# Softmax division moved behind the value sum, results sent early and memsets between scatters, in an attention and mixture-of-experts kernel

## The chip, the cores and the metric

The kernel runs on one core of a Trainium2 chip. The metric is the device time of one execution in microseconds, the median of several runs. The core's engines work side by side and meet at semaphores: TensorE (PE; its weight loads are listed as PEld), VectorE (DVE), ScalarE (ACT), GpSimd (POOL) and SyncE (SP), which only issues DMAs. GpSimd issues the indirect DMAs that scatter rows.

## The reference, cut to what matters

For 16 blocks of 128 tokens by 128 features, each token attends over the 16 heads of its own context token (the softmax runs over 16 keys, not over tokens), and then passes through two of eight experts.

```python
Q_ = Qr @ Wq + bq; K_ = Kr @ Wk + bk; V_ = Vr @ Wv + bv        # (B, L, 16, 64)
scores = jnp.einsum('blhk,blgk->blhg', Q_, K_) / jnp.sqrt(64)
attn = jax.nn.softmax(scores, axis=-1)                          # over g: 16 keys
x = x + jnp.einsum('blhg,blgv->blhv', attn, V_).reshape(B, L, H * D_V) @ Wo + bo
probs = jax.nn.softmax(layernorm(x) @ router_w)                 # 8 experts
gate, index = jax.lax.top_k(probs, 2)
v, y = xn @ (wv * sv)[index], gelu(xn @ (w * s)[index])
x = x + sum over the two experts of gate * ((v * y) @ (w1 * s1)[index])
```

## The kernel before

There are 16 tiles of 128 tokens, in 4 groups of 4. Every engine has its program written out by hand; the order of the lines is the order of the work on that engine, and engines wait for each other by semaphores.

**Attention.** A steady step, numbered by the tile t whose product it makes, works on several tiles at once: `tile_at(g, j, lag)` gives tile t - lag, and `group_at(g, j, lag)` gives a group of four in one step of four (lags NORM 6, LOGITS 7, PLACES 8). VectorE multiplies projected queries by keys (qk, line 1298), TensorE sums them by 16 transposes into PSUM (line 1018), ScalarE copies the sums (line 737) and TensorE turns them back (line 1037). VectorE takes the maximum over keys and subtracts it (lines 1327, 1331), ScalarE takes the exponential (line 824), VectorE sums over keys, takes the reciprocal and multiplies (`normalise`, lines 1345 to 1349). The weighted values pv are made by GpSimd for the first 11 keys and by VectorE for the other 5 (`values`, line 365; POOL_KEYS = 11); VectorE makes all 16 keys for tiles 14 and 15 (POOL_TILES = NT - 2). TensorE sums pv over the keys by 16 transposes into zT (`value_sum`, line 1065), ScalarE copies zT (line 792), and TensorE multiplies it by the output projection and adds bias and x (`output_sum`, lines 1073 to 1076). ScalarE reads the result and its mean and squares (`residual`, line 797).

**Routing.** For each group GpSimd takes the second layernorm's inverse root (`second_rstd`, line 591), ScalarE normalises, TensorE turns the rows (`second_turn`) and multiplies by the router (`router_product`, line 1093), VectorE picks two experts (`choices`, from line 1367), TensorE ranks the tokens (`places`, line 1102) and VectorE turns ranks into row numbers (`positions`, from line 1400). GpSimd scatters the group's rows into a DRAM table sorted by expert (`scatters`, line 629): eight indirect DMAs per group. For groups 0 and 1 they are issued in the steady steps, GpSimd's last step issuing six of group 1; those of groups 2 and 3 follow.

**Feed-forward.** When VectorE has made the early table (line 1435 on) and groups 0 and 1 have landed (`landed`, line 372), SyncE loads the first 9 of 39 sorted tiles (line 469); 8 more follow group 2, and the last 22 follow group 3 and the late table (line 1504). Per tile TensorE turns the rows (line 1130), makes gate and value products (line 1146) and the down product (line 1165); VectorE scales gate weights (line 1516), multiplies (line 1525) and scales the result (line 1534); GpSimd scatters it (line 689) for the first 36 tiles, after all scatters of group 3. For three late tiles GpSimd also works out which tokens own rows (`owners`, lines 673 to 680). At the end SyncE loads pairs of results in five chunks and VectorE adds them to x.

## Time and profile before

| | us |
|---|---|
| median of 3 runs | 239.21 (238.76 to 240.2) |
| the profiled execution's own time | 238.55 |
| its span, first to last instruction | 236.8 |
| TensorE matmuls busy | 220.7 (93%) |
| VectorE busy | 183.4 (77%) |
| GpSimd busy | 147.6 (62%) |
| ScalarE busy | 130.7 (55%) |

[...] The stages in the span: set-up to about 13 us, attention to about 118, feed-forward to about 232, the last additions to the end. [...]

### The profile page before, as it was taken

The numbers are of one execution on the slowest core, as the hardware profiler recorded it, in microseconds if no ns is written. First come the engines' busy times: TensorE is split into PE (matmuls) and PEld (weight loads), VectorE is DVE, ScalarE is ACT, GpSimd is POOL, SyncE is SP. The second block draws the span as 40 slices with busy tenths as digits, with TensorE's granted clock in tenths as the row PEclk, the third lists the DMA queues.
The fourth block names the chain that finished last, engine by engine and source line by source line (L and its number), as shares of the span: only waits on it lengthen the run. The fifth ranks groups of instructions, "written<-read, shape, count | busy, mean of one in ns | idle before, by whom it ended". The sixth has DMA issues, their size and how long they took to land.

```text
span 236.8 us, 6269 instructions
## 1 busy us (share of the span) xinstructions
PE 220.7 (93%) x1855; PEld 210.6 (89%) x1855; DVE 183.4 (77%) x437; ACT 130.7 (55%) x361; POOL 147.6 (62%) x165
## 2 busy tenths in 40 slices
PE   7997999999799979799799999999999999999995
PEld 6895889999698969698699998988999999999994
DVE  2799979988989998999965866777666655766784
ACT  2414655774976587465587765444555545555430
POOL 6968445663489868997875365766555333697130
PEclk9999999999999999999999999999999999999999
DMA  3989999999920000001231032112333200001826
GB/s 113 300 176 347 392 278 369 376 377 381 376 68 14 25 11 34 25 11 45 60 93 37 23 91 70 59 33 68 94 94 100 82 22 26 22 24 26 264 73 200
DMA packets 25954, 31.25 MB, mean 132 GB/s; under 512 B 2572, under 2 KB 17328, under 8 KB 25794
## 3 DMA queue, kind: packets, MB, share of 16 engines
q1 hardware_dynamic: 20380, 24.63, 33.3%
q0 software_dynamic: 2432, 4.77, 6.3%
q10 hardware_dynamic: 3110, 1.47, 2.2%
q8 instruction: 16, 0.26, 0.5%
q14 instruction: 16, 0.13, 0.2%
HBM read 16.26 MB, written 14.85 MB: 131 GB/s over the span
## 4 chain that ended last, share of the span: by engine, by line
PE 53%; DVE 18%; POOL 10%; issue 9%; DMA 5%; DVEq 3%; ACT 2%; SPq 0%; POOLq 0%; ACTq 0%
PE bank L1146 22%; PE bank L1165 11%; POOL routed L629 6%; PE bank L1018 5%; PE bank L1065 5%; DVE qk L1298 4%; PE bank L952 3%; POOL pv L365 2%; DMA pv<-expert_out 2%; PE bank L1130 1%; DVE g_tile L1516 1%; DVEq L1513 1%; PE bank L1073 1%; DVE pv L365 1%; PE bank L1027 1%
## 5 line engine op out<-in xcount | busy, mean ns | idle before, releaser
L689 POOL DMA_INDIRECT expert_out<-yo,xs x36 | 37.8, 1050 | 33.8 <-DVE yo L1534 17.9
L365 POOL TENSOR_TENSOR pv<-probs,ctx_sb 128x1408 f32<-128x1408 f32 x14 | 40.1, 2867 | 21.1 <-DVE probs L1349 21.1
L629 POOL DMA_INDIRECT routed<-rows,pos x32 | 36.1, 1127 | 16.4 <-DMA routed<-rows,pos 7.4
L1146 PE MATMUL bank<-xsT,g_tile 128*128 128x128 f32 x312 | 42.0, 278 | 1.4 <-DVE g_tile L1516 1.3
L1165 PE MATMUL bank<-w_sb,hid 128*128 x312 | 41.5, 276 | 0.1
L1146 PE MATMUL bank<-xsT,v_tile 128*128 128x128 f32 x312 | 41.2, 275 | 0.0
L1146 PEld LDWEIGHTS bank<-xsT,g_tile 128*128 128x128 f32 x312 | 37.9, 192 | 2.9 <-DVE g_tile L1516 2.5
L1516 DVE TENSOR_TENSOR g_tile<-g_sb,g_scale 128x512 f32 x39 | 27.0, 695 | 16.6 <-issue 9.5
L1165 PEld LDWEIGHTS bank<-w_sb,hid 128*128 128x128 f32 x312 | 38.0, 192 | 0.4 <-issue 0.4
L1146 PEld LDWEIGHTS bank<-xsT,v_tile 128*128 128x128 f32 x312 | 38.0, 192 | 0.0
L1298 DVE TENSOR_TENSOR qk<-bank,ctx_ig 128x2048 f32<-128x2048 f32 x16 | 36.5, 2285 | 1.8 <-ACT ctx_ig L715 1.5
L882 ACT ACTIVATE act_sb<-bank 128x512 f32<-128x512 f32 x39 | 23.3, 597 | 24.6 <-PE bank L1146 24.6
L1525 DVE TENSOR_TENSOR hid<-bank,act_sb 128x512 f32<-128x512 f32 x39 | 26.9, 691 | 9.2 <-PE bank L1146 6.9
L1065 PE MATMUL bank<-ident,pv 128*128 128x128 f32 x256 | 31.0, 274 | 1.3 <-DVE pv L365 0.7
L1018 PE MATMUL bank<-ident,qk 128*128 128x128 f32 x256 | 30.6, 273 | 1.4 <-DVE qk L1298 1.4
L870 ACT COPY v_tile<-v_sb 128x512 f32 x39 | 24.1, 619 | 13.6 <-PE bank L1146 11.6
L1065 PEld LDWEIGHTS bank<-ident,pv 128*128 128x128 f32 x256 | 28.7, 142 | 2.9 <-DVE pv L365 1.1
L1018 PEld LDWEIGHTS bank<-ident,qk 128*128 128x128 f32 x256 | 28.4, 141 | 1.8 <-issue 1.8
L1534 DVE SCALAR_TENSOR_TENSOR yo<-bank,xs,wo_sb 128x128 f32<-128x128 f32 x39 | 13.6, 349 | 9.6 <-PE bank L1165 9.0
L365 DVE TENSOR_TENSOR pv<-probs,ctx_sb 128x640 f32<-128x640 f32 (+2 forms) x17 | 20.2, 1196 | 0.0
L875 ACT COPY xsT<-bank 128x128 f32<-128x128 f32 x39 | 10.3, 264 | 10.7 <-PE bank L1130 10.4
L1073 PE MATMUL bank<-o_proj,zT 128*128 128x128 f32 x32 | 7.7, 323 | 6.0 <-ACT zT L792 5.1
(197 smaller groups left out, 324.8 us busy)
## 6 DMA issues: line engine op xcount, KB each, us to landing
routed<-pad_rows SPq DMA_DIRECT2D x4, 2080.0 KB, 20.0
xs<-routed SPq DMA_DIRECT2D x39, 65.0 KB, 1.9
g_sb<-in_L_ffn_w_dram SPq DMA_DIRECT2D x1, 2048.0 KB, 12.0
g_scale<-in_L_ffn_s_dram SPq DMA_DIRECT2D x1, 2048.0 KB, 16.6
v_sb<-in_L_ffn_wv_dram SPq DMA_DIRECT2D x1, 2048.0 KB, 28.2
pv<-expert_out SPq DMA_DIRECT2D x3, 512.0 KB, 4.9
x_sb<-in_x_dram SPq DMA_DIRECT2D x4, 256.0 KB, 5.9
ctx_sb<-in_ctx_dram SPq DMA_DIRECT2D x4, 256.0 KB, 6.2
```

What stands on the lines that cost most here:

```text
L365: return eng.tensor_tensor(pv[:, b, g0:g1, :, :], probs[:, b, :, g0:g1].rearrange("p h g -> p g h").unsqueeze(3).to_broadcast([P, many, H, ...
L629: pool.indirect_dma_start(out=routed[:, :], out_offset=bass.IndirectOffsetOnAxis(ap=pos[:, m % TOP, m // TOP:m // TOP + 1], axis=0), in_=r ...
L689: pool.indirect_dma_start(out=expert_out[:, :], out_offset=bass.IndirectOffsetOnAxis(ap=xs_i[:, t % XB, P:P + 1], axis=0), in_=yo[:, t % X ...
L870: nc.scalar.copy(v_tile[:, c % 2, :], v_sb[:, bass.ds(at, F)]).then_inc(v_tile_ready, 1)
L882: nc.scalar.activation(act_sb[:, c % 2, :], bank[1 + c % 2][:, :], ACT.Gelu_apprx_tanh).then_inc(act_ready, 1)
L1018: mm = nc.tensor.matmul(part, qk[:, b, i, c * P:(c + 1) * P], ident[:, :], start=(i == 0), stop=(i == HD - 1), is_transpose=True)
L1065: mm = nc.tensor.matmul(bank[4][:, 0:P], pv[:, t % 2, key, :, :].rearrange("p h i -> p (h i)"), ident[:, :], start=(key == 0), stop=(key = ...
L1146: mm = nc.tensor.matmul(psum[:, n * P:n * P + P], weights[:, c % 2, n * P:n * P + P], xsT[:, c % 2, :], start=True, stop=True)
L1165: mm = nc.tensor.matmul(y_bank(t, c)[:, 0:P], hid[:, c % 2, n * P:n * P + P], w1_sb[:, bass.ds(y_at + n * P, P)], start=(n == 0), stop=(n ...
L1298: v.tensor_tensor(qk[:, b, :, :].rearrange("p i (h g) -> p i h g", h=H), q_bank(b)[:, 0:P].rearrange("p (i h) -> p i h", i=HD).unsqueeze(3 ...
L1516: v.tensor_tensor(g_tile[:, c % 2, :], g_sb[:, bass.ds(at, F)], g_scale[:, bass.ds(at, F)], ALU.mult).then_inc(g_tile_ready, 1)
L1525: v.tensor_tensor(hid[:, c % 2, :], bank[3 + c % 2][:, :], act_sb[:, c % 2, :], ALU.mult).then_inc(hid_ready, 1)
```

## The change

In attention the exponentials are used as they are. `normalise` is gone; GpSimd and VectorE make pv from unscaled exponentials, VectorE's share first and GpSimd's after it (new wait on pv_dve). One step later `sums` takes the sum over keys and a reciprocal that is written eight times per head (128 columns, head by feature, instead of 16), TensorE turns it (`inv_psum`), ScalarE copies it (`inverse_turned`), and VectorE multiplies zT by it while it moves zT from PSUM (`z_scaled`), where ScalarE copied zT before. `output_sum` now works on tile t - 3 and stands ahead of the second score product; `value_sum` stands behind it. Router product, choices, places and positions move within their steps, places and positions one step later. POOL_TILES becomes NT - 1, so that GpSimd also takes its 11 keys of tile 14. ScalarE's 32 scalings of w1 are spread over seven steps instead of five.

In the feed-forward the scatters of group 3 stand behind the first three result scatters (SOONER = 3). After each scatter of group 3 and after each of the first 27 result scatters GpSimd writes zeros over a tile that is no longer used (`pause`, 512 columns).

```diff
@@ constants
+SOONER = 3
-        rowinv = sb("rowinv", [P, 2, H])
+        rowinv = sb("rowinv", [P, 2, H, HD])
+        invT = sb("invT", [P, 2, P])
-        SHARES = {3: 4, 6: 8, 7: 6, 10: 8, 11: 6}
+        SHARES = {3: 4, 4: 4, 6: 6, 7: 4, 8: 4, 10: 6, 11: 4}
-        POOL_TILES = NT - 2
+        POOL_TILES = NT - 1
@@ gpsimd, step
-                    if a := group_at(g, j, NORM):
-                        second_rstd(a[0])
                     a = tile_at(g, j, 1)
                     if a and a[0] < POOL_TILES:
...
-                        pool.wait_ge(p_normed, t + 1)
+                        pool.wait_ge(p_ready, t + 1)
+                        pool.wait_ge(pv_dve, t + 1)
...
                         values(pool, t, b, 0, POOL_KEYS).then_inc(pv_pool, 1)
+                    if a := group_at(g, j, NORM):
+                        second_rstd(a[0])
@@ gpsimd, scatters and results
+                        if n == NG - 1:
+                            pause()
+                def pause():
+                    if pauses[0]:
+                        pool.wait_ge(paused, pauses[0])
+                    else:
+                        pool.wait_ge(p_ready, NT)
+                    pauses[0] += 1
+                    pool.memset(shifted[:, :, :, :], 0.0).then_inc(paused, 1)
...
-                scatters(NG - 1, 0, G * TOP)
...
                 for t in range(SENT):
+                    if t == SOONER:
+                        scatters(NG - 1, 0, G * TOP)
...
+                    if t < OWNERS:
+                        pause()
@@ scalar
-                def z_turned(t):
...
-                    nc.scalar.copy(zT[:, t % 2, :], bank[4][:, 0:P]).then_inc(zT_ready, 1)
+                def inverse_turned(t):
+                    act.wait_ge(inv_psum, t + 1)
...
+                    nc.scalar.copy(invT[:, t % 2, :], bank[0][:, P:2 * P]).then_inc(invT_ready, 1)
@@ tensor, step (after the 16 transposes of tile t)
-                    if a := group_at(g, j, LOGITS):
-                        second_turn(a[0])
+                    if a := group_at(g, j, PLACES + 1):
+                        places(a[0])
+                    if a := tile_at(g, j, 3):
+                        output_sum(a[0])
+                    if a := group_at(g, j, PLACES):
+                        router_product(a[0])
...
-                    if a := group_at(g, j, PLACES):
-                        places(a[0])
-                    if a := tile_at(g, j, 2):
-                        value_sum(a[0])
...
+                    if a := tile_at(g, j, 2):
+                        value_sum(a[0])
                     if a := group_at(g, j, LOGITS):
-                        router_product(a[0])
-                    if a := tile_at(g, j, 2):
-                        output_sum(a[0])
+                        second_turn(a[0])
@@ tensor, value_sum
+                    pe.wait_ge(inv_ready, t + 1)
...
+                    nc.tensor.transpose(bank[0][:, P:2 * P], rowinv[:, t % 2, :, :].rearrange("p h i -> p (h i)"),
+                                        ident[:, :]).then_inc(inv_psum, 1)
@@ vector, step (after qk of tile t)
+                    if a := tile_at(g, j, 3):
+                        z_scaled(a[0])
                     if a := tile_at(g, j, 1):
...
                         maximum(a[0])
...
+                    if a := group_at(g, j, PLACES + 1):
+                        positions(a[0])
+                    if a := tile_at(g, j, 2):
+                        sums(a[0])
+                    if a := tile_at(g, j, 1):
+                        value_share(a[0], first_key(a[0]))
                     if a := group_at(g, j, PLACES):
                         choices(a[0])
-                    if a := tile_at(g, j, 2):
-                        value_share(a[0])
-                    if a := tile_at(g, j, 1):
-                        normalise(a[0])
-                    if a := group_at(g, j, PLACES):
-                        positions(a[0])
@@ vector
-                    v.reciprocal(rowinv[:, b, :], rowsum[:, b, :]).then_inc(inv_ready, 1)
-                    dve.wait_ge(inv_ready, t + 1)
-                    v.tensor_tensor(probs[:, b, :, :], probs[:, b, :, :],
-                                    rowinv[:, b, :].unsqueeze(2).to_broadcast([P, H, H]), ALU.mult).then_inc(p_normed, 1)
+                    v.reciprocal(rowinv[:, b, :, :], rowsum[:, b, :].unsqueeze(2).to_broadcast([P, H, HD])).then_inc(inv_ready, 1)
+                def z_scaled(t):
...
+                    dve.wait_ge(zT_psum, t + 1)
+                    dve.wait_ge(invT_ready, t + 1)
...
+                    v.tensor_tensor(zT[:, t % 2, :], bank[4][:, 0:P], invT[:, t % 2, :], ALU.mult).then_inc(zT_ready, 1)
@@ vector, after the steady steps
-                value_share(NT - 2, 0)
                 maximum(NT - 1)
+                z_scaled(NT - 3)
+                sums(NT - 2)
+                early_table()
                 choices(NG - 2)
-                normalise(NT - 1)
-                early_table()
-                positions(NG - 2)
+                sums(NT - 1)
+                z_scaled(NT - 2)
                 value_share(NT - 1, 0, H // 2)
                 value_share(NT - 1, H // 2)
+                positions(NG - 2)
                 gate_weights(0, 0)
+                z_scaled(NT - 1)
```

## Rows read from the trace of the kernel before

**Rows 1.** The page's chain that ended last: share of the span by engine.

```profile
PE 53%; DVE 18%; POOL 10%; issue 9%; DMA 5%; DVEq 3%; ACT 2%; SPq 0%; POOLq 0%; ACTq 0%
```

**Rows 2.** Chain of waits in order of time, hand-over: start us, us, what.

```profile
111.07 2.31 DMA routed<-rows,pos
...
116.79 0.33 PE bank L1130
```

**Rows 3.** Timeline, TensorE weight loads, quiet step: start, us, engine, line, operation [idle before].

```profile
44.73 1.78 PEld L1018 LDWEIGHTS bank<-ident,qk 128*128 128x128 f32 x16
...
49.28 0.30 PEld L1073 LDWEIGHTS bank<-o_proj,zT 128*128 128x128 f32 x2 [0.37 <-ACT zT L792]
...
50.17 1.78 PEld L1018 LDWEIGHTS bank<-ident,qk 128*128 128x128 f32 x16
```

**Rows 4.** Timeline of VectorE in one quiet attention step.

```profile
25.13 2.28 DVE L1298 TENSOR_TENSOR qk<-bank,ctx_ig 128x2048 f32<-128x2048 f32 x1
27.33 0.42 DVE L1327 TENSOR_REDUCE neg_max<-bank 128x16 f32<-128x256 f32 x1
...
28.12 0.81 DVE L365 TENSOR_TENSOR pv<-probs,ctx_sb 128x640 f32<-128x640 f32 x1
28.85 0.41 DVE L1345 TENSOR_REDUCE rowsum<-probs 128x16 f32<-128x256 f32 x1
29.30 0.25 DVE L1347 RECIPROCAL rowinv<-rowsum 128x16 f32<-128x16 f32 x1
29.58 0.42 DVE L1349 TENSOR_TENSOR probs<-probs,rowinv 128x256 f32<-128x256 f32 x1
31.50 2.29 DVE L1298 TENSOR_TENSOR qk<-bank,ctx_ig 128x2048 f32<-128x2048 f32 x1 [1.49 <-ACT ctx_ig L715]
```

**Rows 5.** Groups of instructions by line and form: busy us, mean ns, idle before.

```profile
L1347 DVE RECIPROCAL rowinv<-rowsum 128x16 f32<-128x16 f32 x16 | 4.0, 253 | 0.5
...
L1285 DVE COPY o_proj<-bank 128x128 f32<-128x128 f32 x1 | 0.3, 269 | 0.0
...
L1405 DVE RECIPROCAL bank<-bank 128x4 f32<-128x4 f32 x4 | 0.8, 188 | 0.0
```

**Rows 6.** Timeline of GpSimd at the end of attention.

```profile
98.96 2.85 POOL L365 TENSOR_TENSOR pv<-probs,ctx_sb 128x1408 f32<-128x1408 f32 x1
101.98 1.46 POOL L629 DMA_INDIRECT routed<-rows,pos  x1 [0.17 <-issue]
103.74 3.00 POOL L629 DMA_INDIRECT routed<-rows,pos  x1 [0.30 <-issue]
107.04 0.97 POOL L629 DMA_INDIRECT routed<-rows,pos  x1 [0.31 <-issue]
```

**Rows 7.** Timeline of VectorE at the end of attention.

```profile
99.48 3.01 DVE L365 TENSOR_TENSOR pv<-probs,ctx_sb 128x640 f32<-128x640 f32 x1
...
103.60 2.29 DVE L365 TENSOR_TENSOR pv<-probs,ctx_sb 128x2048 f32<-128x2048 f32 x1
...
106.61 0.17 DVE L1367 MAX8 top<-bank 128x8 f32<-128x8 f32 x1
...
108.76 0.41 DVE L1345 TENSOR_REDUCE rowsum<-probs 128x16 f32<-128x256 f32 x1
...
112.22 0.20 DVE L1400 TENSOR_REDUCE bank<-r 128x4 f32<-128x32 f32 x1
...
113.05 2.36 DVE L365 TENSOR_TENSOR pv<-probs,ctx_sb 128x1024 f32<-128x1024 f32 x2
```

**Rows 8.** Timeline of GpSimd in the feed-forward.

```profile
136.70 0.97 POOL L629 DMA_INDIRECT routed<-rows,pos  x1 [2.92 <-ACT rows L816]
...
203.57 0.97 POOL L689 DMA_INDIRECT expert_out<-yo,xs  x1 [1.47 <-DVE yo L1534]
```

**Rows 9.** Groups of instructions by line: a memset of GpSimd in the set-up.

```profile
L556 POOL MEMSET pad_rows<- 128x520 f32 x1 | 0.5, 531 | 0.1
```

**Rows 10.** Waits of SyncE's queue: who waited for whom, us, times, longest.

```profile
SPq L468 <- DVE row_off L1504: 12.2, 1, 12.2
```

68 lines of the change are left out of this document (41 added, 27 removed).

## The prediction

> **What bounds the kernel now.** I read the page first, for its chain by engine, then the chain of waits in order of time, then the timelines of TensorE, VectorE and GpSimd, one step of attention at a time. The chain runs over TensorE, VectorE and GpSimd together [rows 1], so one share names no bound; each stage has its own. The feed-forward stage, from 118 us on, is paced by TensorE, and the change leaves its per-tile work alone. It begins when the rows of token group 1 are in DRAM: the last of their eight scatters is issued at 111.07 and lands 2.31 later, at 113.38, and TensorE turns the first loaded tile at 116.79 [rows 2]. Whatever moves that scatter moves the rest.
>
> In a quiet attention step TensorE repeats after 50.17 - 44.73 = 5.44 us, of which 0.37 is a wait for ScalarE's copy of zT; 16 transposes take 1.78, so 0.11 each [rows 3]. VectorE's pace from start to start is 2.20 for the product qk, 0.79 for maximum and shift, 0.73 for its share of pv, 0.45 for rowsum, 0.28 for the reciprocal and 0.34 for the normalising (a row's 0.42 less the 0.08 by which neighbours overlap, as 0.81 against 0.73): 4.79 together, 0.65 under TensorE [rows 4]. VectorE also loses time to GpSimd: its pv share took 3.01 instead of 0.81 at 99.48, ending 0.68 after GpSimd's own pv, which ran from 98.96 to 101.81 [rows 4, 6, 7].
>
> **The change part by part, TensorE.** The zT wait goes, since output_sum now uses a value from the step before: -0.37. One transpose of the reciprocals is added: +0.11. A quiet step needs 5.18.
>
> **VectorE.** The normalising goes. z_scaled comes, 128 columns from PSUM, like the copy of 0.27 [rows 5], a pace of 0.19. The reciprocal grows from 16 to 128 columns, which no row shows. Below: if a column cost what a copied one does (1.05 ns, from 640 columns in 0.81 and 2048 in 2.29 [rows 4, 7]), 0.25 + 112 x 1.05 ns = 0.37. From the reciprocal's own two rows, 4 columns in 188 ns and 16 in 253, a column costs 5.4 ns: 0.86. Above: with the fixed part of those same pv rows, 0.14, a column costs (253 - 140) / 16 = 7.1 ns: 1.05. I take 0.95, between the two that use the reciprocal's own rows. The step is 2.20 + 0.19 + 0.79 + 0.45 + 0.87 + 0.73 = 5.23, and VectorE, not TensorE, sets it. GpSimd's pv now waits for VectorE's share of the same tile, so it runs under qk, z_scaled and maximum, and the blocked pv shares go.
>
> **ScalarE.** It copies invT where it copied zT, 128 columns each, and keeps its 32 scalings of w1 in other steps: nothing, covered by its own idle time (2% of the chain [rows 1]); without the cover one copy of 0.27 per step [rows 5].
>
> **Routing steps.** Twice in the steady steps a group is routed. choices (2.15, 108.76 - 106.61 [rows 7]) now closes the step and needs the router's logits, which TensorE has only after this step's qk, 16 transposes, 5 matmuls of output_sum and 8 of the router: 1.78 + 0.55 + 0.88 + 0.1 = 3.3 after qk. VectorE is there at 3.03: a wait of 0.25. One step on, positions (0.83, 113.05 - 112.22 [rows 7]) stands right behind maximum, 0.98 after qk, and needs places, which stands behind the 16 transposes: 1.78 + 0.44 + 0.1 = 2.3, a wait of 1.3. In that step sums and the pv share queue behind it, and the next qk behind them. The two steps take 5.23 + 0.25 + 2.15 = 7.63 and 5.23 + 1.3 + 0.83 = 7.36.
>
> **Sum up to the last step.** The product of tile 4 waited 1.49 for a copy of ScalarE and began at 31.50 [rows 4]; without the zT wait ahead of it I put it at 31.0 (bounds 30.0 and 31.5). Four quiet steps: 51.9. One group of four steps (7.63 + 7.36 + 2 x 5.23 = 25.45): 77.4. Two routing steps, 92.4, and two quiet ones: VectorE ends its share of tile 14 at 102.8, where before it was done normalising that tile at 103.60 [rows 7]. All of the attention rewrite brings 0.8.
>
> **GpSimd at the hand-over.** Before, GpSimd's last pv was tile 13's, and six scatters followed at 101.98, the second 1.76 after the first [rows 6]; from 107.04 to 111.07 they came 1.34 apart, one of them slow, so I take 1.3. Now POOL_TILES = NT - 1 puts tile 14's pv (2.85) ahead of them, and it waits for VectorE's share: 102.9 to 105.75, first scatter at 105.9, second 107.7, sixth 112.9. That is 1.8 later than 111.07, though the second no longer loses 2.0 (3.00 against 0.97, ending 0.85 after VectorE's two-input pv of tile 14 [rows 6, 7]). VectorE's whole pv of tile 15 (2.36) comes after maximum 0.79, z_scaled of tile 13 (behind value_sum of tile 13, which ends near 104.75), sums 1.32, the early table 2.39 (112.22 - 108.76 less the old normalising chain, 1.07), choices 2.15, sums 1.32 and z_scaled: it starts at 112.3, and the sixth scatter meets it. Blocked as its forerunner was, it ends at 114.7 + 0.85 = 115.5 and lands 1.34 later (2.31 - 0.97), at 116.85: 3.5 later than 113.38. [...] The row of 3.00 speaks for the block, and I keep it. VectorE's own way to the first gate weights is then shorter than the scatter's, so nothing else is late.
>
> **Results sent early and memsets.** Three results go out while GpSimd idled 2.92 for ScalarE's rows [rows 8]; nobody waits for them. The last group's eight scatters end later by eight memsets (0.53 for 520 columns [rows 9]); SyncE waits 12.2 for the late table anyway [rows 10], which is the cover. From 136.70 to 203.57 GpSimd did 8 + 27 scatters in 66.9 [rows 8]. After: 32 with memset at 0.97 + 0.17 + 0.55 = 1.69 each, 54, fits; at 1.46 a scatter, as the one right behind pv [rows 6], 2.18 each, 70, it would be 3 late. I take 0, keep 0 to 3.
>
> Sum on the profiled execution: 238.55 + 3.5 = 242.0. The median of the runs lies 0.66 above that execution: **242.7**.
>
> **Rivals.** *No measurable change.* The sixth scatter escapes the block (+1.8), or the reciprocal costs 0.37: TensorE then sets the quiet steps at 5.18, the routing steps take 7.7 and 6.85, since they wait for TensorE and not for the reciprocal, and VectorE ends at 101.5, which gives +0.5 free and +2.2 blocked. 239.7 to 241.4. For it: the scatter and pv start within 0.6 of each other; against it: both rows of the reciprocal.
>
> *Faster: TensorE keeps the pace through routing.* VectorE runs so far ahead that choices and positions cost TensorE only its own matmuls, 1.8 per group: 31.0 + 12 x 5.18 + 3.6 = 96.8, six scatters by 106.9, -4.2, so 235.0 (236.7 with the block). It decides where VectorE's four steps, 4 x (4.28 + reciprocal) + 2.98, stay under TensorE's 22.5: at a reciprocal under 0.6. Against it: both waits hang on the qk that VectorE itself has just written.
>
> *Dearer.* The reciprocal costs 1.05: 12 x 0.1 = +1.2, 243.9; with the memsets late as well up to 246.9. [...] The trace shows 7.1 ns a column at most.
>
> **How the numbers follow.** Forecast (241.3 to 244.5) 0.42; no measurable change 0.27; dearer (243.9 to 247) 0.19; faster 0.12. A measurement of this kernel tells about 1% from no change, 236.8 to 241.6. Slower is 0.42 + 0.19 = 0.61, same 0.27, faster 0.12. The range of 8 in 10 leaves out the faster rival and the far end of the dear one: 238.0 to 246.5.
>
> **What would show it.** A reciprocal of 128 columns near 0.95 and quiet steps near 5.2 with VectorE never waiting; positions with 1.3 of idle before it; GpSimd's pv 15 times, the sixth scatter of group 1 at 113, over 2 long beside VectorE's 1024-column pv; the first tile of the feed-forward turned near 120.3 (before 116.79); from there to the end as many us as before. I am wrong if the reciprocal is under 0.6 with routing steps under 6.5, or if the last scatter of group 1 starts before 111.

## Result and profile after

The changed kernel takes 253.45 us (median of 10 runs, 252.11 to 255.03), beside 239.63 for the kernel before in the same rounds (238.76 to 240.85): ratio 1.057, 95% interval 1.053 to 1.061. A second set of runs of the same changed kernel, further down, gave 1.051 [1.047, 1.056]. So it is slower, as forecast, but by 13.8 us, not by the 3.5 that were forecast, and outside the range. The profiled execution took 254.61 us with a span of 252.9, against 238.55 and 236.8 before. Times further down are medians over all executions of a kernel, while the ratios leave out executions more than 1.5% above the fastest of their kernel, of which six kernels have one.

Two rows of the page of the changed kernel; the first answers to [rows 1]. Its shares add up to 66% only, against 100% before, so a third of the span is in no step of the chain that it shows; the two can't be compared share by share. The second is the granted clock of TensorE in 40 slices, in tenths, which is 9 (90% or more) in all slices of the kernel before; its mean over the span is 0.973, and 1.000 before.

```profile
PE 36%; DVE 14%; issue 6%; POOL 3%; DVEq 3%; DMA 2%; ACT 2%; ACTq 0%; POOLq 0%; SPq 0%
...
PEclk9979999999799997999799999999999999999999
```

The 16.1 us between the two spans fall into five stretches, cut at rows that both traces have: the product qk of tile 4, that of tile 15, and the first and the last result tile yo.

| stretch | before | after | more |
|---|---|---|---|
| start to qk of tile 4 | 31.50 | 31.91 | 0.4 |
| qk of tile 4 to qk of tile 15 | 64.68 | 75.43 | 10.75 |
| qk of tile 15 to first yo | 26.68 | 29.60 | 2.9 |
| first yo to last yo | 109.75 | 111.57 | 1.8 |
| last yo to end | 4.19 | 4.39 | 0.2 |

The quiet steps came out as worked out. Timeline of VectorE in one of them (start, us, engine, line, operation); it answers to [rows 4]:

```profile
37.26 2.28 DVE L1329 TENSOR_TENSOR qk<-bank,ctx_ig 128x2048 f32<-128x2048 f32 x1
39.45 0.28 DVE L1393 TENSOR_TENSOR zT<-bank,invT 128x128 f32<-128x128 f32 x1
39.65 0.42 DVE L1360 TENSOR_REDUCE neg_max<-bank 128x16 f32<-128x256 f32 x1
40.10 0.42 DVE L1364 TENSOR_TENSOR shifted<-bank,neg_max 128x256 f32<-128x256 f32 x1
40.44 0.41 DVE L1378 TENSOR_REDUCE rowsum<-probs 128x16 f32<-128x256 f32 x1
40.88 0.95 DVE L1382 RECIPROCAL rowinv<-rowsum 128x128 f32<-128x128 f32 x1
41.75 0.76 DVE L372 TENSOR_TENSOR pv<-probs,ctx_sb 128x640 f32<-128x640 f32 x1
42.43 2.28 DVE L1329 TENSOR_TENSOR qk<-bank,ctx_ig 128x2048 f32<-128x2048 f32 x1
```

The reciprocal takes 0.95, the step 42.43 - 37.26 = 5.17, and no row waits. The other quiet steps take 5.17 to 5.35, but for tile 7's (5.73), in which z_scaled waits 0.46 for TensorE's value_sum. The steps that route a group are the ones that grew. VectorE in the pair of tiles 8 and 9 and, behind the "...", in that of tiles 12 and 13 (in brackets the idle time before a row, and what ended it):

```profile
56.63 0.29 DVE L1393 TENSOR_TENSOR zT<-bank,invT 128x128 f32<-128x128 f32 x1 [0.91 <-PE bank L1092]
60.50 0.17 DVE L1410 MAX8 top<-bank 128x8 f32<-128x8 f32 x1 [0.80 <-issue]
62.81 2.27 DVE L1329 TENSOR_TENSOR qk<-bank,ctx_ig 128x2048 f32<-128x2048 f32 x1
69.39 0.20 DVE L1443 TENSOR_REDUCE bank<-r 128x4 f32<-128x32 f32 x1 [3.32 <-PE bank L1130]
72.19 2.28 DVE L1329 TENSOR_TENSOR qk<-bank,ctx_ig 128x2048 f32<-128x2048 f32 x1
...
86.19 0.29 DVE L1393 TENSOR_TENSOR zT<-bank,invT 128x128 f32<-128x128 f32 x1 [1.26 <-PE bank L1092]
91.98 1.13 DVE L1430 TENSOR_TENSOR_SCAN runs<-keep,picked 128x40 f32<-128x40 f32 x1
99.24 0.20 DVE L1443 TENSOR_REDUCE bank<-r 128x4 f32<-128x32 f32 x1 [2.87 <-PE bank L1130]
```

The step with choices (MAX8 is its first instruction) takes 9.37 and 10.47, the step with positions (L1443) 9.38 and 8.93. That is 38.15 for the four, where the prediction had 2 x (7.63 + 7.36) = 29.98.

In the choices steps the question is when the logits are there. These rows show the step's qk on VectorE, then TensorE's 16 transposes of the scores and the eight matmuls of the router, in both steps:

```profile
53.44 2.28 DVE L1329 TENSOR_TENSOR qk<-bank,ctx_ig 128x2048 f32<-128x2048 f32 x1
57.20 1.91 PE L1040 MATMUL bank<-ident,qk 128*128 128x128 f32 x16
59.50 0.96 PE L1120 MATMUL bank<-router,xn2T 128*128 128x8 f32 x8
...
82.64 2.28 DVE L1329 TENSOR_TENSOR qk<-bank,ctx_ig 128x2048 f32<-128x2048 f32 x1
86.75 1.91 PE L1040 MATMUL bank<-ident,qk 128*128 128x128 f32 x16
89.06 0.96 PE L1120 MATMUL bank<-router,xn2T 128*128 128x8 f32 x8
```

The product qk ends at 55.72 and 84.92. TensorE begins the scores only 1.48 and 1.83 later, and the router's last matmul ends 4.74 and 5.10 behind qk, where the prediction had 3.3. Choices starts 0.04 after it both times. The view names "issue" for that wait and not the router, so this link is read from the times.

In front of positions VectorE waits 3.32 and 2.87 for places, not 1.3. TensorE in the first of these waits, and the windows around it (busy time of TensorE, weight loads, VectorE, ScalarE, GpSimd, granted clock, DMA):

```profile
65.24 0.33 PE L1028 MATMUL bank<-ident,xn 128*128 128x128 f32 x1 [1.65 <-ACT xn L805]
65.41 3.50 PE L1040 MATMUL bank<-ident,qk 128*128 128x128 f32 x16
...
64.00:66.00 2.00, 0.76 (x5) 0.76 (x6) 1.97 (x4) 1.19 (x4) 0.00 (x0) 0.88 1.06 375
66.00:68.00 2.00, 2.00 (x11) 2.00 (x10) 0.07 (x1) 0.42 (x1) 0.00 (x0) 0.50 0.56 183
```

TensorE idles 1.65, and then 16 transposes that take 1.91 at a granted clock of 1.00 take 3.50: the granted clock is at 0.50 from 66 to 68 us, half of that. The same happens behind the last step, where the clock is at 0.50 from 124 to 126 us. TensorE there, up to the first turned tile of the feed-forward stage; the last two rows are GpSimd's first and sixth scatter (they answer to [rows 2, 6]):

```profile
122.29 0.42 PE L1129 MATMUL bank<-picked,before 128*128 128x32 f32 x2 [2.23 <-DVE runs L1430]
123.83 0.80 PE L1100 MATMUL bank<-o_proj,zT 128*128 128x128 f32 x2 [0.91 <-DVE zT L1393]
125.06 3.08 PE L974 MATMUL bank<-ident 128*128 128x128 f32 x18
128.09 1.91 PE L1092 MATMUL bank<-ident,pv 128*128 128x128 f32 x16
129.98 0.31 PE L1159 MATMUL bank<-ident,xs 128*128 128x128 f32 x1
...
115.75 1.07 POOL L637 DMA_INDIRECT routed<-rows,pos  x1 [0.16 <-issue]
122.28 0.97 POOL L637 DMA_INDIRECT routed<-rows,pos  x1 [0.30 <-issue]
```

From the start of the sixth scatter to the first turned tile it is 7.70; before, 116.79 - 111.07 = 5.72 [rows 2].

### The profile page after: what moved, and what is told of

Same layout as the page of the kernel before. It is cut to its first block, busy times and chain, and to the rows that moved or that the text cites. A ratio compares the mean times of both kernels' runs of the same rounds, so it can differ in the third digit from the quotient of the medians.

```text
span 252.9 us, 6391 instructions
## 1 busy us (share of the span) xinstructions
PE 230.7 (91%) x1871; PEld 219.2 (87%) x1871; DVE 186.2 (74%) x438; ACT 131.0 (52%) x360; POOL 166.0 (66%) x201
## 4 chain that ended last, share of the span: by engine, by line
PE 36%; DVE 14%; issue 6%; POOL 3%; DVEq 3%; DMA 2%; ACT 2%; ACTq 0%; POOLq 0%; SPq 0%
PE bank L1175 19%; PE bank L1194 10%; DVE qk L1329 3%; PE bank L1040 2%; POOL routed L637 2%; PE bank L1092 2%; DMA pv<-expert_out 2%; DVEq L1556 1%; PE bank L974 1%; DVEq L1575 1%; DVE g_tile L1559 1%; PE bank L1159 1%; DMA expert_out<-yo,xs 1%; ACT xn L854 1%; DVE yo L1577 1%
## 5 line engine op out<-in xcount | busy, mean ns | idle before, releaser
L372 POOL TENSOR_TENSOR pv<-probs,ctx_sb 128x1408 f32<-128x1408 f32 x15 | 43.1, 2872 | 32.7 <-DVE pv L372 31.4
L711 POOL DMA_INDIRECT expert_out<-yo,xs x36 | 36.0, 1001 | 23.0 <-DVE yo L1577 11.7
L637 POOL DMA_INDIRECT routed<-rows,pos x32 | 34.2, 1069 | 14.9 <-issue 7.8
L1040 PE MATMUL bank<-ident,qk 128*128 128x128 f32 x256 | 34.9, 296 | 1.4 <-DVE qk L1329 1.4
L1040 PEld LDWEIGHTS bank<-ident,qk 128*128 128x128 f32 x256 | 31.6, 153 | 2.7 <-issue 2.7
L1092 PE MATMUL bank<-ident,pv 128*128 128x128 f32 x256 | 30.7, 273 | 2.4 <-ACT x_sb L818 2.4
L1092 PEld LDWEIGHTS bank<-ident,pv 128*128 128x128 f32 x256 | 28.1, 141 | 3.3 <-issue 3.3
L654 POOL MEMSET shifted<- 128x512 f32 x35 | 19.1, 546 | 0.0
L845 ACT ACTIVATE probs<-shifted 128x256 f32<-128x256 f32 x16 | 6.7, 417 | 19.7 <-DVE shifted L1364 19.7
L757 ACT COPY scoresT<-bank 128x256 f32<-128x256 f32 x16 | 6.0, 372 | 19.8 <-PE bank L1040 19.8
```

What stands on the lines that cost most here:

```text
L372: return eng.tensor_tensor(pv[:, b, g0:g1, :, :], probs[:, b, :, g0:g1].rearrange("p h g -> p g h").unsqueeze(3).to_broadcast([P, many, H, ...
L637: pool.indirect_dma_start(out=routed[:, :], out_offset=bass.IndirectOffsetOnAxis(ap=pos[:, m % TOP, m // TOP:m // TOP + 1], axis=0), in_=r ...
L711: pool.indirect_dma_start(out=expert_out[:, :], out_offset=bass.IndirectOffsetOnAxis(ap=xs_i[:, t % XB, P:P + 1], axis=0), in_=yo[:, t % X ...
L1040: mm = nc.tensor.matmul(part, qk[:, b, i, c * P:(c + 1) * P], ident[:, :], start=(i == 0), stop=(i == HD - 1), is_transpose=True)
L1092: mm = nc.tensor.matmul(bank[4][:, 0:P], pv[:, t % 2, key, :, :].rearrange("p h i -> p (h i)"), ident[:, :], start=(key == 0), stop=(key = ...
```

## The experiments

**Theories.** A: the new order of the routing steps makes VectorE and TensorE wait for each other, and the half clock, seen behind TensorE's idle gap of 1.65 and after that of 2.23, adds to it. B: the wide reciprocal costs it, by filling VectorE. C: ScalarE's order (xn behind two row copies, 1.13 together, and six scalings of w1; the residual behind normed) idles TensorE. D: GpSimd's pv of tile 14 ahead of six scatters. E: the order behind the last step. F: the memsets and the early results. All ratios are against the kernel before on the same chip; the changed kernel itself stands at 1.057 and 1.051, so single edits between 1.047 and 1.058 can't be told from it. "Pairs" are the lengths of the choices and positions steps of tiles 8, 9 and of tiles 12, 13 in the profiled execution, and "tail" is the time from qk of tile 15 to the first yo. These come from one execution of each kernel, and the executions of one kernel differ by 3 us and more.

| kernel | ratio [95%] | pair 8, 9 | pair 12, 13 | qk of tile 15 | tail |
|---|---|---|---|---|---|
| changed | 1.057 [1.053, 1.061] | 9.37 + 9.38 | 10.47 + 8.93 | 107.34 | 29.60 |
| changed, again | 1.051 [1.047, 1.056] | 9.38 + 7.72 | 10.46 + 9.23 | 106.02 | 30.67 |
| positions last | 1.040 [1.037, 1.043] | 9.38 + 5.98 | 10.35 + 7.12 | 101.35 | 29.75 |
| 14 unused matmuls | 1.066 [1.064, 1.069] | 9.37 + 8.98 | 10.47 + 8.23 | 106.34 | 30.66 |
| 7 unused matmuls | 1.053 [1.047, 1.059] | 9.38 + 7.72 | 10.49 + 7.57 | 103.22 | 30.66 |
| narrow reciprocal | 1.032 [1.030, 1.035] | 10.10 + 8.83 | 10.28 + 6.94 | 102.41 | 27.51 |
| xn early | 1.050 [1.043, 1.057] | 9.59 + 7.57 | 10.49 + 7.56 | 103.87 | 30.66 |
| residual first | 1.048 [1.043, 1.052] | 9.31 + 7.85 | 10.07 + 7.57 | 102.87 | 28.65 |
| z_scaled behind maximum | 1.052 [1.044, 1.061] | 9.89 + 9.53 | 9.98 + 7.57 | 105.25 | 28.11 |
| pv of tile 14 on VectorE | 1.059 [1.054, 1.063] | 9.38 + 7.72 | 10.50 + 7.57 | 103.21 | 33.40 |
| other tail | 1.036 [1.032, 1.040] | 9.38 + 9.38 | 10.48 + 8.99 | 106.29 | 29.56 |
| before with memsets | 1.0046 [1.0025, 1.0067] | | | 97.07 | 26.71 |
| positions, reciprocal, matmuls | 1.023 [1.019, 1.027] | 10.10 + 5.89 | 10.91 + 5.59 | 99.03 | 29.16 |
| choices later | 1.058 [1.051, 1.066] | 6.19 + 11.87 | 6.42 + 11.87 | 104.34 | 30.45 |
| choices later, all repaired | 1.038 [1.032, 1.044] | 5.69 + 10.54 | 5.56 + 10.16 | 99.75 | 29.64 |

### Order of the routing steps

**Positions at the end of the step**, behind sums and the pv share.

```diff
-                    if a := group_at(g, j, PLACES + 1):
-                        positions(a[0])
                     if a := tile_at(g, j, 2):
                         sums(a[0])
                     if a := tile_at(g, j, 1):
                         value_share(a[0], first_key(a[0]))
+                    if a := group_at(g, j, PLACES + 1):
+                        positions(a[0])
```

> Changed kernel with positions moved behind sums and the pv share, to the end of its step. Theory A (the order in the routing steps ties VectorE to TensorE): the wait of 3.32 and 2.87 us in front of positions is filled by sums (1.32) and the pv share (0.73), so the two positions steps shrink from 9.38 and 8.93 to about 7.1 and 7.1; 4 us less, 249.5. Rival B (the reciprocal of 128 columns is what costs): VectorE does the same work, no change, 253.5. Rival C (ScalarE's late xn holds TensorE): no change, 253.5.

249.34 us. The positions steps fall to 5.98 and 7.12: sums and the pv share now run while TensorE turns the scores, and in the first of them positions waits for nothing. A is borne out for this step, and the time fell by the 4 us it gave. Part of that is less lost clock and not order; the section on adding up takes the two apart. The choices steps stay at 9.38 and 10.35.

**Choices a step later as well**, behind maximum, with positions at the end of that step and places behind value_sum. ScalarE's exponential of the logits and the group's counts move a step later with them; the diff shows VectorE's part.

```diff
...
                     if a := group_at(g, j, PLACES + 1):
-                        positions(a[0])
+                        choices(a[0])
                     if a := tile_at(g, j, 2):
                         sums(a[0])
                     if a := tile_at(g, j, 1):
                         value_share(a[0], first_key(a[0]))
-                    if a := group_at(g, j, PLACES):
-                        choices(a[0])
+                    if a := group_at(g, j, PLACES + 1):
+                        positions(a[0])
...
```

> Changed kernel with choices moved from the end of its step to the next step behind maximum, positions to the end of that step, places on TensorE behind value_sum, and the group's counts one step later. Theory A (VectorE stands in the routing steps for results of TensorE that are not due yet): the logits are there long before choices, so the step that was 9.37 and 10.47 becomes 5.7, and the one that was 9.38 and 8.93 becomes 8.3 (5.23 + 2.3 + 0.83): 4.7 and 5.4 us less, about 243.5. Rival (the routing work itself, not its place, makes the steps long; for instance GpSimd's pv holding VectorE, 1.13 instead of 0.24 for the scan): the sum of each pair stays near 19, 253.

253.27: nothing gained. The first step of a pair falls to 6.19, but the second grows to 11.87. TensorE waited 1.65 for ScalarE's xn and then did value_sum ahead of places, so positions came last of all. Row of VectorE in this run:

```profile
69.58 0.20 DVE L1444 TENSOR_REDUCE bank<-r 128x4 f32<-128x32 f32 x1 [2.33 <-PE bank L1131]
```

**The same, with these three repaired**: places ahead of value_sum, first_normed ahead of the row copies and scalings, the residual ahead of normed. The diff shows the first, on TensorE; the other two are the single edits under "ScalarE's order" below.

```diff
...
+                    if a := group_at(g, j, PLACES + 1):
+                        places(a[0])
                     if a := tile_at(g, j, 2):
                         value_sum(a[0])
-                    if a := group_at(g, j, PLACES + 1):
-                        places(a[0])
```

> Changed kernel with choices and positions both one step later as in the run where choices moved, but places ahead of value_sum, first_normed ahead of the row copies and scalings, the residual ahead of normed. If the last attempt failed because of where places and xn stood (2.33 of wait for places, 1.65 for xn): the pair of steps that was 18.75 and 19.40 becomes 5.5 + 7.8, about 11 us less, 242 to 243. If the routing work is long wherever it stands: 250 or more.

248.4 us, 5 less than the changed kernel and not 11. The pairs are 16.2 and 15.7; in the kernel before, the pairs of tiles 7, 8 and of 11, 12, which carry the routing there, took 14.4 and 14.5. VectorE in the second step of the first pair shows what is left:

```profile
61.69 0.29 DVE L1394 TENSOR_TENSOR zT<-bank,invT 128x128 f32<-128x128 f32 x1 [1.58 <-PE bank L1093]
62.69 0.17 DVE L1411 MAX8 top<-bank 128x8 f32<-128x8 f32 x1
67.54 0.20 DVE L1444 TENSOR_REDUCE bank<-r 128x4 f32<-128x32 f32 x1 [0.62 <-ACT r L878]
```

Choices waits for nothing now, but z_scaled waits 1.58 for value_sum: TensorE entered the step late, with second_turn and the router's products behind it. Positions still waits 0.62, for a result of ScalarE. My reading is that the router's eight matmuls (0.96) and second_turn (0.60) find no idle time, since in quiet steps VectorE needs 5.17 and TensorE, where it waits for nothing, 5.14 (39.43 - 34.29 in the changed kernel).

**z_scaled behind maximum**, 0.79 later, with nothing else changed.

```diff
-                    if a := tile_at(g, j, 3):
-                        z_scaled(a[0])
                     if a := tile_at(g, j, 1):
...
                         maximum(a[0])
...
+                    if a := tile_at(g, j, 3):
+                        z_scaled(a[0])
```

> Changed kernel with z_scaled behind maximum and shift instead of ahead of them, 0.79 later on VectorE. If VectorE's wait for value_sum there (0.46, 0.91, 1.26, and 2.18 behind the last step) is what lengthens the routing steps: those waits shrink by 0.79 each, 2 to 3 us less, 250.5 to 251.5. If TensorE's own chain (value_sum, second_turn, score transposes, router) sets the time of choices: 253 to 253.5, the wait moving to choices.

252.53, with executions from 251.00 to 256.05, so the time alone does not choose between the two. VectorE in its choices steps:

```profile
56.49 0.29 DVE L1393 TENSOR_TENSOR zT<-bank,invT 128x128 f32<-128x128 f32 x1 [0.80 <-PE bank L1092]
60.37 0.17 DVE L1410 MAX8 top<-bank 128x8 f32<-128x8 f32 x1 [1.59 <-issue]
86.05 0.29 DVE L1393 TENSOR_TENSOR zT<-bank,invT 128x128 f32<-128x128 f32 x1 [0.58 <-PE bank L1092]
89.92 0.17 DVE L1410 MAX8 top<-bank 128x8 f32<-128x8 f32 x1 [1.59 <-issue]
```

The wait in front of z_scaled shrinks from 0.91 and 1.26 to 0.80 and 0.58, and the wait in front of choices grows from 0.80 to 1.59; the steps take 9.89 and 9.98. Together the choices steps are as long as before the edit (19.87 against 19.84): the waits of VectorE only trade names, and TensorE's chain sets when choices can start.

### TensorE's clock

**14 and 7 unused matmuls** in the positions steps, where TensorE idles for xn (two passes each).

```diff
+                        if group_at(g, j, PLACES + 1):
+                            keep_warm(14, bank[0][:, 256:512])
                         pe.wait_ge(xn_ready, t + 1)
```

> Changed kernel with 14 unused 128-column matmuls on TensorE in each positions step, in the idle time before it waits for xn. Theory A with the clock as its amplifier: the 16 score transposes behind qk take 1.8 to 2.0 again instead of 3.19 and 2.98, the granted clock there is 1.00, and each positions step is 1.2 to 1.7 shorter: about 250.5. If the fall of the clock costs nothing because something else ends last: 253.5. If the added matmuls are themselves in the way: above 254.

> Changed kernel with 7 unused matmuls (two passes of 0.11 each, 1.55 us) on TensorE ahead of the wait for xn in the positions steps, half as many as in the run with 14. If 14 were too many and the clock is a cause: granted clock 1.00 there, the 16 score transposes 1.9, each positions step about 7.5 instead of 9.38 and 8.93, and 250 to 251. If the clock is no cause: 253.5.

256.62 and 252.79. With 14 the granted clock stayed at 1.00 and the 16 transposes took 1.91, but 28 passes took 3.29, and the transpose of xn came 3.75 behind the step's qk instead of 2.43: they were in the way. With 7 the positions steps are 7.72 and 7.57 at a granted clock of 1.00, yet the total is that of the changed kernel. The profiled execution was 4.1 ahead of the changed kernel's at qk of tile 15. It lost 1.06 of that in the tail, where its 18 warming passes took 4.05 at a granted clock of 0.50, and the rest behind it: 0.8 up to the last yo and 1.4 from there to the end. So keeping the clock up here gained nothing over several executions. These runs alone don't settle what the half clock costs: the run with pv of tile 14 on VectorE has 7.72 and 7.57 too, with the changed kernel's code in those steps.

**The changed kernel a second time.**

> The changed kernel itself, unchanged, for a second profile. If the fall of TensorE's clock in the positions steps belongs to the kernel: steps of 9.4 and 8.9 again, 253.5. If it comes in some executions only: one or both positions steps at 7.6 to 7.7 with a granted clock of 1.00, in an execution some 1.5 to 3 us shorter.

252.66. In the first positions step the clock stayed up, in the second it fell. TensorE in the first, and the windows of both:

```profile
65.29 0.33 PE L1028 MATMUL bank<-ident,xn 128*128 128x128 f32 x1 [1.66 <-ACT xn L805]
65.46 1.91 PE L1040 MATMUL bank<-ident,qk 128*128 128x128 f32 x16
...
66.00:68.00 2.00, 2.00 (x21) 2.00 (x20) 0.34 (x3) 0.79 (x2) 0.00 (x0) 1.00 0.46 149
...
94.00:96.00 2.00, 2.00 (x11) 2.00 (x12) 0.72 (x2) 0.42 (x1) 0.97 (x1) 0.53 0.21 67
96.00:98.00 2.00, 2.00 (x13) 2.00 (x12) 0.08 (x1) 0.37 (x1) 0.00 (x0) 0.61 0.00 0
```

The same instructions behind the same idle of 1.65 to 1.66 take 1.91 or 3.50, and the step 7.72 or 9.38. So the fall of the clock is worth 1.66 here, and 1.36 in the second pair (8.93 against the 7.57 of other runs, whose edits leave that step alone), and it comes in some executions only. The expectation that this one would be shorter was wrong: it took 255.28, because its granted clock was also at 0.50 from 122 to 128 us, behind the last step (tail 30.67).

### The reciprocal

**16 columns on VectorE, spread to 128 by ScalarE.**

```diff
-                    v.reciprocal(rowinv[:, b, :, :], rowsum[:, b, :].unsqueeze(2).to_broadcast([P, H, HD])).then_inc(inv_ready, 1)
+                    v.reciprocal(rowinv16[:, b, :], rowsum[:, b, :]).then_inc(inv16_ready, 1)
+                    # on ScalarE, behind the copy of scoresT
+                    nc.scalar.copy(rowinv[:, t % 2, :, :],
+                                   rowinv16[:, t % 2, :].unsqueeze(2).to_broadcast([P, H, HD])).then_inc(inv_ready, 1)
```

> Changed kernel with the reciprocal over 16 columns on VectorE and its spreading to 128 columns by a copy of ScalarE. Rival B (the wide reciprocal is what costs): 0.7 less in each of twelve attention steps and twice in the tail, about 9 us, 244.5. Theory A: quiet steps are held by TensorE at 5.18 anyway (0.05 to 0.1 less each), the routing steps lose 0.7 each only where sums stands behind positions, the tail up to 1.3: 2 to 4 us less, 250. If ScalarE's added copy is late for TensorE: 253 or more.

247.58: 5.9 us less, between what A and B gave. The reciprocal takes 0.25, but quiet steps are 4.67, 5.14, 5.14, 5.73, 4.50, 5.73 and 4.62, so most of the 0.7 turns into a wait for TensorE. VectorE ahead of and in the first choices step:

```profile
44.82 0.25 DVE L1396 RECIPROCAL rowinv<-rowsum 128x16 f32<-128x16 f32 x1
49.10 0.29 DVE L1407 TENSOR_TENSOR zT<-bank,invT 128x128 f32<-128x128 f32 x1 [1.14 <-PE bank L1106]
55.48 0.29 DVE L1407 TENSOR_TENSOR zT<-bank,invT 128x128 f32<-128x128 f32 x1 [1.79 <-PE bank L1106]
```

The choices steps don't shrink (10.10, 10.28). The gain is a few quiet steps, a shorter second positions step, and a tail of 27.51. Its profiled execution also had fewer falls of the clock (one slice under 9 in its row of the page, against four in the changed kernel's). Set beside executions of the changed kernel with the same mean clock, about 4 us of the gain are left (see the section on adding up).

### ScalarE's order

first_normed behind inverse_turned instead of behind value_scales:

> Changed kernel with first_normed on ScalarE moved ahead of the logits' exponential, the row copies and the w1 scalings of its step. Rival C (ScalarE's late xn idles TensorE and so lowers its clock): the idle 1.65 before the transpose of xn goes, twice, and with it the slow transposes, about 5 us, 248.5. Theory A: TensorE then idles for qk, which VectorE ends 0.2 to 0.7 later than xn came, so the wait only changes its name: 252.5 to 253.5.

The residual first:

```diff
-                    if a := group_at(g, j, LOGITS):
-                        normed(a[0], 0, G // 2)
                     if a := tile_at(g, j, 3):
                         residual(a[0])
                         second_mean(a[0])
                         second_squares(a[0])
+                    if a := group_at(g, j, LOGITS):
+                        normed(a[0], 0, G // 2)
```

> Changed kernel with the residual and its statistics ahead of normed on ScalarE in the steps that do both. In those three steps value_sum waits 0.26 and 0.62, and in the last 2.4 in the run with GpSimd's fourteen tiles, for the residual behind normed, which waits for GpSimd's shift. If that wait sets the pace there: 1 to 2 us less, 251.5 to 252.5. If VectorE's order alone sets it: 253.5.

252.58 and 251.07, neither told from the changed kernel. The profiled execution of the first is its longest (254.75). In the first TensorE waits for qk instead of xn, as A had it. In the second the waits in front of z_scaled fall to 0.86 and 0.86 and those in front of choices rise from 0.80 to 0.92; the choices steps are 9.31 and 10.07. Even with both edits, in the run with choices later and all repaired, TensorE begins the scores 1.36 behind qk, against 1.48 here. C is a small part at most.

### Hand-over, tail and memsets

**pv of tile 14 on VectorE alone.**

```diff
-        POOL_TILES = NT - 1
+        POOL_TILES = NT - 2
```

> Changed kernel with POOL_TILES back at NT - 2: GpSimd does no pv for tile 14, VectorE does all 16 keys of it. If the hand-over is held by GpSimd (pv of tile 14, 2.86, ahead of six scatters): the sixth scatter starts 2 to 3 us earlier than 122.28 and the time is about 251.3. If VectorE's own tail holds it (1.6 more for the whole pv): 253.5 to 255.

254.16. The sixth scatter moves up, from 14.94 behind qk of tile 15 to 116.63 - 103.21 = 13.42, but the tail grows to 33.40, in part at about half clock (value_sum's 16 transposes took 3.57 at a granted clock of 0.60 and 0.55, the warming passes 4.05 at 0.50): normed waits 2.03 for GpSimd's shift, the residual behind it makes value_sum wait 2.40, z_scaled of tile 13 waits 4.18, and TensorE turns the first tile only at 129.96, at the place of the changed kernel's 129.98 though this execution was 4.1 ahead of it at qk of tile 15. D isn't borne out: with the six scatters 1.5 sooner the time is not shorter, as VectorE's longer share and the waits above take the gain.

**Another order behind the last step.**

```diff
-                places(NG - 2)
                 output_sum(NT - 2)
                 keep_warm(9, bank[5])
+                places(NG - 2)
...
-                choices(NG - 2)
-                sums(NT - 1)
                 z_scaled(NT - 2)
+                choices(NG - 2)
+                sums(NT - 1)
...
+                gates_in(NG - 2)
                 value_weights(0, 0)
                 load_gelu()
-                gates_in(NG - 2)
```

> Changed kernel with another order behind the last step: z_scaled of tile 14 ahead of choices on VectorE, output_sum of tile 14 and the nine warming matmuls ahead of places on TensorE, gates_in ahead of the load of the gelu table on ScalarE. If these waits of the tail carry part of the loss (the load of the gelu table ahead of xsT 1.3, rows late for GpSimd's scatters 1.7): about 251. If the last scatter of group 1 alone sets the start of the feed-forward stage: 253 to 253.5.

248.68, 4.8 us less, more than expected. Three rows of its profiled execution, of GpSimd and TensorE:

```profile
121.23 0.99 POOL L637 DMA_INDIRECT routed<-rows,pos  x1 [0.30 <-issue]
120.05 2.17 PE L974 MATMUL bank<-ident 128*128 128x128 f32 x18
126.71 0.33 PE L1159 MATMUL bank<-ident,xs 128*128 128x128 f32 x1 [0.39 <-DMA xs<-routed]
```

From the sixth scatter to the first turned tile it is 5.48 again, ended by the load and not by TensorE. The gap between the second and the third yo is back at 4.39 from 5.89; the run that joins positions, reciprocal and matmuls below has 4.39 there too, without this edit, so the edit's part in that is not shown. This execution was the longest of its five (252.27; the others 247.63 to 250.22): the clock was at 0.50 from 130 to 132 us, the first gate and value products took 2.05 and 1.78, and its tail (29.56) is no shorter than the changed kernel's. What the 4.8 us consist of the profile doesn't show; at equal mean clock about 2 of them are left.

**The kernel before with only the memsets and the early results.**

```diff
                             bounds_check=last_row).then_inc(scattered[n][m % 2], 16)
+                        if n == NG - 1:
+                            pause()
...
-                scatters(NG - 1, 0, G * TOP)
...
                 for t in range(SENT):
+                    if t == SOONER:
+                        scatters(NG - 1, 0, G * TOP)
...
+                    if t < OWNERS:
+                        pause()
```

> Kernel before with only the other half of the change: three results sent ahead of the last group's scatters, and a memset behind each of those scatters and of the later ones. Theory A (the attention rewrite makes the whole difference): as before, 239.6, within 0.5. Rival (the memsets or the earlier results carry part of the loss): 1 to 3 us more, 240.6 to 242.6.

240.66: 1.1 us more [0.6, 1.6]. The other half of the change is not free, but it is a small part. Where the 1.1 lies isn't settled: the stretch from first to last yo is 110.59 against 109.75, spread over single tiles.

### Do the gains add up?

Each of these joins edits shown above.

**Positions last, narrow reciprocal and 7 unused matmuls.**

> Changed kernel with positions at the end of its step, the reciprocal over 16 columns spread by ScalarE, and 7 unused matmuls on TensorE ahead of the wait for xn in the positions steps. If order, reciprocal and clock are causes of their own: the 4.1 and 5.9 us of the two single edits add up to most of 10, and the time is 243 to 245. If they are one cause seen twice: 246.5 to 247.5, no better than the reciprocal alone.

244.96: 8.5 us less than the changed kernel, most of 4.1 + 5.9. Order and reciprocal are causes of their own.

**Choices later, narrow reciprocal and the other tail.**

> The same with the reciprocal over 16 columns spread by ScalarE and the other order behind the last step. If place of routing, width of the reciprocal and order of the tail are causes of their own, their gains of about 10, 5.9 and 4.8 add up to more than the loss of 13.8, and the time is 236 to 239, at or under the kernel before. If they overlap: 240 to 243.

**Choices later with all three repaired, narrow reciprocal and the other tail.**

> The same with the reciprocal over 16 columns spread by ScalarE and the other order behind the last step. If the causes add up: 237 to 239.5. If the tail is held by the scatters whatever stands before: 239.5 to 242.

**The run before this one, with all of pv of tile 14 on VectorE.**

> The same with VectorE doing all of pv of tile 14. If the six scatters behind GpSimd's pv now hold the hand-over: 1 to 2 us less than with GpSimd's pv, 236 to 238. If VectorE holds it: the same or up to 1 more.

**Positions last, narrow reciprocal, both edits of ScalarE's order and the other tail.**

> Changed kernel with positions at the end of its step (counts one step later, since they wait for positions), the reciprocal over 16 columns spread by ScalarE, the residual ahead of normed, first_normed ahead of the row copies, and the other order behind the last step; choices stays at the end of its step. If the causes add up (4.1 + 5.9 + 2.4 + about 3): 240 to 242, near the kernel before. If all of them only shorten waits that the coupling of VectorE and TensorE gives back: 244 to 245, as the other combinations.

250.77, 244.32, 245.42 and 246.67: ratios 1.043 [1.037, 1.050], 1.018 [1.015, 1.021], 1.019 [1.014, 1.023] and 1.029 [1.025, 1.034]. The first, second and fourth stand above both alternatives expected of them. The third came out by its second alternative: without GpSimd's pv of tile 14 nothing is gained, once more. The best takes back 9 of the 13.8 us and still isn't the kernel before; no version found is. Its choices and positions pairs are 5.55 + 11.36 and 5.54 + 10.98 for a VectorE that now does 0.7 less a step, no shorter than without the narrow reciprocal (16.2 and 15.7). In the last of the four, choices under GpSimd's pv cost most (a step of 11.70):

```profile
87.09 1.93 DVE L1444 TENSOR_TENSOR_SCAN runs<-keep,picked 128x40 f32<-128x40 f32 x1
86.04 2.88 POOL L374 TENSOR_TENSOR pv<-probs,ctx_sb 128x1408 f32<-128x1408 f32 x1
```

**The same with the clock held equal.** Every execution, profiled or not, has on record its time and the mean of the granted clock over its span. Comparing executions with a mean clock of 0.985 to 0.987 takes the half clock out of the gains, as far as the mean shows it:

| kernel | executions at a mean clock of 0.985 to 0.987, us |
|---|---|
| changed | 251.78 to 252.56 |
| 14 unused matmuls | 255.33, 255.41 |
| 7 unused matmuls | 252.53 to 253.79 |
| pv of tile 14 on VectorE | 253.12 |
| xn early | 251.40 |
| z_scaled behind maximum | 251.00, 251.19 |
| residual first | 250.32 |
| other tail | 250.22 |
| positions last | 248.88 to 249.42 |
| narrow reciprocal | 248.16 |
| choices later | 252.93 to 253.44 |
| choices later, all repaired | 247.1, 247.3 |
| positions, reciprocal, matmuls | 245.02, 245.54 |

Positions last is worth about 3 us, the narrow reciprocal about 4 and both together about 7, so A and B add up. The other tail is worth about 2; 7 unused matmuls are worth nothing, and 14 cost 3. Most rows rest on one to three executions.

## Why the prediction was right in direction and wrong in size

**The direction was luck.** The prediction had attention end 0.8 earlier and put the whole loss of 3.5 on the sixth scatter, behind GpSimd's pv of tile 14 and blocked by VectorE's pv. Measured, the stretch from qk of tile 4 to that of tile 15 alone lost 10.75; the block did not happen at that scatter, and the kernel without GpSimd's pv of tile 14 is no faster. So slower came true for another reason than the one given.

**Reciprocal, quiet step, start.** Right: 0.95 and 5.2 as forecast, with VectorE as the engine that sets the step. qk of tile 4 began at 31.91, not 31.0. Of that, 0.5 was there at the first qk already (11.07; 10.55 to 10.57 in other executions), and about 0.6 came with a granted clock of 0.58 and 0.57 from 14 to 18 us. Runs whose edits leave this stretch alone and whose clock stayed up began at 30.7 to 30.8, within the bounds.

**Routing steps: the terms that were mis-sized.** The prediction counted each wait from VectorE's qk, as if TensorE stood ready behind it, and gave 7.63 and 7.36. Measured are 9.37 + 9.38 and 10.47 + 8.93. The waits account for the differences, to 0.15:

- Choices step, +1.74 and +2.84: z_scaled waits 0.91 and 1.26 (forecast 0); choices waits 0.80 (forecast 0.25); choices takes 2.31 and 3.05 (forecast 2.15), the latter because its scan took 1.13 and ended 0.12 after GpSimd's pv.
- Positions step, +2.02 and +1.57: the wait for places is 3.32 and 2.87 instead of 1.3. At a granted clock of 1.00, in the second profile of the same kernel, it is 1.66 in a step of 7.72, close to the forecast of 7.36. The rest is the half clock, which the prediction did not have.

The step of the argument that failed is the one that put the logits 3.3 behind qk. They came 4.74 and 5.10 behind it, because TensorE began the scores 1.48 and 1.83 after qk had ended: it was still at value_sum and at second_turn (0.44) of the step before, and had waited there for ScalarE, 0.36 for xn and 0.26 and 0.62 for the residual's x_sb. The prediction put these at nothing. The experiments agree: moving VectorE's side (z_scaled behind maximum) leaves the choices steps as long as they were, and what helps is to give VectorE work to do while TensorE catches up (positions last). The four routing steps make 8.2 of the 9.8 us by which VectorE is later than forecast at the end of tile 14 (112.6 against 102.8). A further thought is argued and not shown: before, VectorE needed 0.65 less than TensorE in a quiet step, and the routing work may have gone partly into that; after, both need about 5.2. Against it as the whole reason: the narrow reciprocal gives VectorE 0.7 back, and the choices steps stay at 10.10 and 10.28.

**Scatters.** Half right. GpSimd's pv came 15 times, and the sixth scatter 9.7 behind VectorE's share of tile 14, where 10.1 was forecast. The block did not happen there: VectorE's pv of tile 15 started at 123.69, after the last scatter (122.28), and all six took 0.97 to 1.07. z_scaled of tile 13 had waited 2.18 for TensorE, so VectorE was too late to collide. The block itself is seen elsewhere. A scatter of an earlier step of the changed kernel and, behind the "...", the sixth scatter with the narrow reciprocal, where the collision that was forecast does happen:

```profile
88.50 0.76 DVE L372 TENSOR_TENSOR pv<-probs,ctx_sb 128x640 f32<-128x640 f32 x1
88.53 1.56 POOL L637 DMA_INDIRECT routed<-rows,pos  x1 [0.30 <-issue]
...
117.27 2.35 DVE L374 TENSOR_TENSOR pv<-probs,ctx_sb 128x1024 f32<-128x1024 f32 x2
117.51 1.82 POOL L639 DMA_INDIRECT routed<-rows,pos  x1 [0.30 <-issue]
```

The first ends 0.83 after VectorE's pv, as the row of the kernel before ended 0.85 after it; two more in the changed kernel end 0.84 and 0.86 after it. The second takes 1.82 and not over 2: tile 15's pv is two instructions of 1.22 each, and the scatter ends 0.85 after the first of them. The forecast had it wait for the whole. With z_scaled behind maximum the pv is over when the scatter of that place starts, at 88.40, and it takes 0.97. What in the scatter is held, no run shows.

**The way to the first products.** Missed: the prediction carried the old 5.7 from the scatter to the turned tile. It became 7.70, because places waited 2.23 for choices, z_scaled of tile 14 stood behind choices, and the warming matmuls then ran in part at half clock (3.08 for 2.17; granted 0.50 from 124 to 126 us). The other tail removes it (5.48).

**Memsets and early results.** Predicted 0 to 3, taken as 0; 1.1 measured. The terms of the dearer rival (a reciprocal of 1.05, late memsets) were not what made it dear, and no rival had the half clock or the delayed TensorE.

**The half clock as a whole** the prediction did not have. From rows: 1.66 and 1.36 in the positions steps, about 0.6 at the start (about 1.2 in the second profile, whose granted clock was 0.61 and 0.53 from 22 to 26 us), up to 1.9 in the warming passes (4.05 against 2.17). Which of them an execution has differs. Over 17 executions of the changed kernel the time follows the mean granted clock: 251.78 to 252.56 us at 0.986, 252.66 to 253.77 at 0.980, 254.61 to 255.28 at 0.973; the kernel before has 0.991 to 1.000. As an estimate from these, 2.8 us per 0.013, the half clock costs the changed kernel some 4 us in the middle execution and the kernel before about 1. So about 3 of the 13.8 us are the clock. Positions last and the narrow reciprocal take back about 7 of the rest. The 4.7 us by which the best version still stands above the kernel before stay unexplained.

## What to carry to other kernels

When an operation is put between two engines that already alternate, add its wait on both sides: work out when the *other* engine will reach the point, from its own queue of the step before, and not from the instruction that it nominally depends on. Two engines tuned to the same step length, 5.17 and 5.14 here, have no place for occasional work; look at the steps that carry extra work first, since quiet steps that come out as forecast say nothing about them. And look at the matmuls behind an idle gap on TensorE, in more than one execution: here 16 transposes took 3.50 behind a gap of 1.65 in one execution and 1.91 behind 1.66 in another.

## What the runs showed of the hardware

- In the changed kernel TensorE's granted clock was at 0.50 behind two idle gaps of 1.65 us and after one of 2.23: 16 transposes took 3.50 and 2.98 instead of 1.91. It was also at 0.58 and 0.57 from 14 to 18 us, after TensorE had been busy all the time from 6 to 14. Behind an equal gap of 1.66, in another execution, it stayed at 1.00, and with choices later also behind one of 2.63 (16 transposes took 1.94). The length of one gap does not decide it.
- A reciprocal of 128 columns takes 0.953 us, one of 16 takes 0.253: 6.25 ns a column more.
- A scan of VectorE with two inputs, 0.24 us when alone, took 1.13 and 1.93 and ended 0.12 and 0.10 us after GpSimd's pv, which had started before it.
- Scatters of GpSimd that started under a pv product of VectorE ended some time after that product: those of the changed kernel took 1.30 to 1.56 us instead of 0.97 to 1.15 and ended 0.83 to 0.86 after it, and with the narrow reciprocal one took 1.82, ending 0.85 after the first of two products. Under VectorE's qk this was not seen: a scatter that started under it at 83.06 took 1.08 and ended 0.78 before it.
